# Routing in four chunks, and per-graph experts on column halves with weights fetched per graph

## The diff under test

The routing has four chunks of 3, 4, 5 and 4 groups. The rows of the first two, again seven groups, feed the first 49 items; the scatter of these rows begins at group 7 and not at 10, with 3, 3, 3, 3, 4, 4, 4, 4 tiles a group. The routing's steps are spread over more groups of the first stage, and VectorE's and GpSimd's normalisation work for finished groups moves by one group. In the last stage the per-graph expert stands two rounds behind the graph layers; its two graphs of a tile write partitions 0 to 63 and 64 to 127 with 64-column operands, and the matrix of each graph (eight of 256 KB a group) is fetched from DRAM into one of two slots once the choice is known. The zeroed operand and the register loads on TensorE are gone.

```diff
-CHUNK_G = (7, 6, 3)
+CHUNK_G = (3, 4, 5, 4)
+CHUNKS = len(CHUNK_G)
-FG = CHUNK_G[0]
+FIRST = 2
+FG = sum(CHUNK_G[0:FIRST])
...
-        n3z = c(GT * KD * 2 * P, "p (j k g n) -> p j k g n", j=GT, k=KD, g=2)
+        n3T = c(2 * GT * KD * P, "p (s j k n) -> p s j k n", s=2, j=GT, k=KD)
-        we_sb = c(E1 * KD * D)
+        we_sb = c(2 * GT * 2 * KD * D, "p (s j b k n) -> p s j b k n", s=2, j=GT, b=2, k=KD)
...
-        SCATTER_FROM = 10
-        UNITS = 5
-        TILES_BEFORE_LOAD = (8, 6, 6, 4, 0, 0)
-        ROUTE_AT = (8, 14)
+        SCATTER_FROM = 7
+        UNITS = (3, 3, 3, 3, 4, 4, 4, 4, 0)
+        TILES_BEFORE_LOAD = (8, 4, 4, 4, 0, 0)
+        ROUTE_AT = (4, 8, 13)
...
+            def load_we(g):
+                sp.wait_ge(expert_ready, g.n + 1)
+                sp.sem_inc(sp_held, 1)
+                wait(sp, out_mm, 2 * (g.n - 1))
+                sp.sem_inc(sp_held, 1)
+                for j in range(GT):
+                    for b in range(2):
+                        e = sp.value_load(expert[b * NODES:b * NODES + 1, g.slot, j:j + 1], min_val=0, max_val=E1 - 1)
+                        sp.dma_start(we_sb[:, g.slot, j, b], we[ds(e, 1), :, :].rearrange("e (k p) n -> p (e k) n", p=P)
+                                     ).then_inc(we_in[g.slot], 16)
+
-            def stage_c(nxt2, nxt, prev):
+            def stage_c(nxt2, nxt, prev, prev2):
                 def body(h, par):
                     if nxt:
                         load_adj_c(At(h, par, 1))
+                    if prev:
+                        load_we(At(h, par, -1))
+                    if prev2:
+                        store_out(At(h, par, -2))
                     if nxt2:
                         load_c(At(h, par, 2))
-                    if prev:
-                        store_out(At(h, par, -1))
...
             def graph_expert(g, pair):
 
-                pe.wait_ge(expert_ready, g.n + 1)
+                pe.wait_ge(we_in[g.slot], 16 * 2 * GT * (g.used + 1))
+                pe.wait_ge(n3T_ready, 2 * g.n + pair + 1)
                 wait(pe, ysum_done, 2 * (g.n - 1) + pair + 1)
-                pe.sem_inc(pe_held, 1)
                 for j in range(2):
-                    for b in range(2):
-                        e = pe.value_load(expert[b * NODES:b * NODES + 1, g.slot, 2 * pair + j:2 * pair + j + 1],
-                                          min_val=0, max_val=E1 - 1)
-                        for k in range(KD):
-                            mm = pe.matmul(bank[6 + pair][:, j * D:(j + 1) * D], n3z[:, 2 * pair + j, k, b],
-                                           we_sb[:, ds(e * (KD * D) + k * D, D)],
-                                           start=(b == 0 and k == 0), stop=(b == 1 and k == KD - 1))
+                    for k in range(KD):
+                        for b in range(2):
+                            rows = slice(b * NODES, (b + 1) * NODES)
+                            mm = pe.matmul(bank[6 + pair][rows, j * D:(j + 1) * D],
+                                           n3T[:, g.slot, 2 * pair + j, k, rows], we_sb[:, g.slot, 2 * pair + j, b, k],
+                                           start=(k == 0), stop=(k == KD - 1))
                 mm.then_inc(out_mm, 1)
...
-            def stage_c(cur, prev):
+            def stage_c(cur, prev, prev2):
...
                     if prev:
                         graph_logits(gp)
+                    if prev2:
+                        graph_expert(gpp, 0)
                     if cur:
                         times_adj(g, 2)
                         times_w(g, 2, (0,))
                     if prev:
                         spread_gate(gp)
+                    if prev2:
+                        graph_expert(gpp, 1)
                     if cur:
                         times_w(g, 2, (1,))
-                    if prev:
-                        graph_expert(gp, 0)
-                        graph_expert(gp, 1)
```

More of the change, by code:

```diff
@@ L40 @@
 E1 = 16
-CHUNK_G = (7, 6, 3)
+CHUNK_G = (3, 4, 5, 4)
+CHUNKS = len(CHUNK_G)
 CHUNK_T = tuple(GT * n for n in CHUNK_G)
-CHUNK_T0 = tuple(sum(CHUNK_T[0:i]) for i in range(3))
+CHUNK_T0 = tuple(sum(CHUNK_T[0:i]) for i in range(CHUNKS))
 HT = max(CHUNK_T)
-FG = CHUNK_G[0]
+FIRST = 2
+FG = sum(CHUNK_G[0:FIRST])
 XS = 7
@@ L50 @@
 MOST_PAD = E0 * (P - 1) // P
-FI = 2 * CHUNK_T[0] - MOST_PAD
+FI = 2 * GT * FG - MOST_PAD
 ITEMS = 2 * TILES + MOST_PAD
@@ L343, in program @@
         ys_out = [sem(f"ys_out{s}") for s in range(2)]
-        we_in = sem("we_in")
-        n3z_zeroed = sem("n3z_zeroed")
+        we_in = [sem(f"we_in{s}") for s in range(2)]
         x2_in = [sem(f"x2_in{s}") for s in range(2)]
@@ L370, in program @@
         n3T_mm = sem("n3T_mm")
-        n3z_ready = sem("n3z_ready")
+        n3T_ready = sem("n3T_ready")
         m_done = sem("m_done")
@@ L549, in body @@
                         load_adj_c(At(h, par, 1))
+                    if prev:
+                        load_we(At(h, par, -1))
+                    if prev2:
+                        store_out(At(h, par, -2))
                     if nxt2:
                         load_c(At(h, par, 2))
-                    if prev:
-                        store_out(At(h, par, -1))
-                return body
[L556 to L560, removed]
+                return body
+            straight(0, 1, stage_c(True, False, False, False))
+            straight(1, 2, stage_c(True, True, True, False))
+            straight(2, 4, stage_c(True, True, True, True))
+            looped(sp, 4, GROUPS - 2, stage_c(True, True, True, True))
+            straight(GROUPS - 2, GROUPS - 1, stage_c(False, True, True, True))
+            straight(GROUPS - 1, GROUPS + 1, stage_c(False, False, True, True))
+            straight(GROUPS + 1, GROUPS + 2, stage_c(False, False, False, True))
             sp.wait_ge(out_out, 16 * GROUPS)
@@ L657, in _ @@
             for g in range(GROUPS):
-                if g + 2 < GROUPS:
-                    rsqrt_x(g + 2)
+                if g >= 2:
+                    rsqrt_x1(g - 2)
                 if 1 <= g <= 6:
@@ L666, in _ @@
                     load_raw(2)
-                if g == SCATTER_FROM - 1:
                     load_for_scatter(0)
                     load_for_scatter(1)
[L670 to L674, removed]
+                now = UNITS[g - SCATTER_FROM] if g >= SCATTER_FROM else 0
+                for u in range(now):
+                    if unit == 0:
+                        rsqrt_x(g + 2)
+                        pool.wait_ge(routed, 1)
+                    elif unit == CHUNK_T0[1]:
+                        rsqrt_x(g + 2)
+                        pool.wait_ge(routed, 2)
+                    elif u == 2 and unit > CHUNK_T0[1] + 2 and g + 2 < GROUPS:
+                        rsqrt_x(g + 2)
+                    elif u == 2 and 2 < unit < CHUNK_T0[1]:
+                        rsqrt_x(g + 2)
                     scatter(unit // GT, unit % GT)
                     unit += 1
+                if not now and g + 2 < GROUPS:
+                    rsqrt_x(g + 2)
             for unit in range(unit, GT * FG):
                 scatter(unit // GT, unit % GT)
+            rsqrt_x1(GROUPS - 2)
             rsqrt_x1(GROUPS - 1)
             unit = GT * FG
-            pool.wait_ge(routed, 2)
+            pool.wait_ge(routed, 3)
             for q, tiles in zip(range(2, E0), TILES_BEFORE_LOAD):
@@ L687, in _ @@
                 prepare(q, q, q % 2)
-            assert unit == CHUNK_T0[2]
-            pool.wait_ge(routed, 3)
+            assert unit == CHUNK_T0[3]
+            pool.wait_ge(routed, 4)
             for unit in range(unit, TILES):
@@ L728, in body @@
                         gather_y(At(h, par, 2))
+                    if nxt:
+                        norm2(At(h, par, 1))
                     if prev:
                         gather_be(At(h, par, -1))
-                    if nxt:
-                        norm2(At(h, par, 1))
                     if cur:
@@ L819, in _ @@
                 copy_zv(GT * g)
+                for part in range(CHUNKS - 1):
+                    if g == ROUTE_AT[part] + 1:
+                        route_exp_of(part, 0)
+                    elif g == ROUTE_AT[part] + 2:
+                        route_exp_of(part, 2)
                 copy_xnT(2 * g + 1)
@@ L825, in _ @@
                     exp_w(g - 1)
[L826 to L830, removed]
                 copy_zv(GT * g + 2)
@@ L834, in _ @@
                     norm_x(g + 1, 1)
-                if g in ROUTE_AT:
-                    route_exp_of(ROUTE_AT.index(g), 1)
+                if g - 1 in ROUTE_AT:
+                    route_exp_of(ROUTE_AT.index(g - 1), 1)
                 copy_zv(GT * g + 3)
@@ L872, in _ @@
             straight(2, 6, stage_f(True, True, True))
-            route_exp_of(2, 0)
+            route_exp_of(3, 0)
             straight(6, 8, stage_f(True, True, True))
-            route_exp_of(2, 1)
+            route_exp_of(3, 1)
             straight(8, 10, stage_f(True, True, True))
```

(147 more changed lines are left out.)

32 lines of the change are left out of this document (10 added, 22 removed).

## The computation

```python
x = x + attention(_layernorm(x), adj)     # w = q . (adj @ k), softmax over a graph's nodes, times v
x = x + sparse_experts(_layernorm(x))     # 8 experts, the best 2 of each token, F = 512
x = x + gcn3(_layernorm(x), adj)          # three layers adj @ (x @ W) + b, relu between
x = x + graph_expert(_layernorm(x))       # one of 16 experts for each graph:
#   scores = softmax(mean(x, axis=1) @ Wg + bg);  idx = argmax(scores);  gate = scores[idx]
#   y = x @ We[idx] + be[idx];  result = gate * y
```

## Baseline

| | before |
|---|---|
| median of 3 runs | 1467.93 us (1462.27 to 1469.23) |
| profiled execution, its own time | 1464.79 us |
| its span | 1463.1 us |
| TensorE busy | 1323.7 us, 90% |
| VectorE busy | 788.9 us, 54% |
| GpSimd busy | 631.5 us, 43% |
| ScalarE busy | 526.0 us, 36% |
| DMA moved | 192.79 MB, mean 132 GB/s |
| TensorE busy from 250 to 300 us | 17.16 us, granted clock 0.62 |

### Its profile

How to read it: one execution, slowest core, us unless ns; L and a number is a source line. 1 busy time by engine, 2 the same in 40 slices (tenths; PEclk the granted TensorE clock), 3 DMA queues, 4 the chain that set the end, 5 groups by cost and what they waited for, 6 DMA issues and landing times.

```text
span 1463.1 us, 28080 instructions
## 1 busy us (share of the span) xinstructions
PE 1323.7 (90%) x7186; PEld 1072.3 (73%) x7187; DVE 788.9 (54%) x2158; ACT 526.0 (36%) x1113; POOL 631.5 (43%) x777
## 2 busy tenths in 40 slices
PE   6998986298789996999999999995899999999996
PEld 4565553187678885888888988884777777777784
DVE  2678767256744442444444444443666666666663
ACT  3566543243123231232323232322443443443441
POOL 2552368716653386033203320015555655655522
PEclk9999998599899998999999999997999999999998
DMA  9375455526564567564324431112343333443312
GB/s 294 111 224 158 148 175 182 182 88 200 164 189 165 159 207 216 166 191 147 97 97 140 140 97 53 55 60 76 87 112 86 104 114 85 107 109 85 108 33 58
DMA packets 151090, 192.79 MB, mean 132 GB/s; under 512 B 31361, under 2 KB 124289, under 8 KB 151041
## 3 DMA queue, kind: packets, MB, share of 16 engines
q0 software_dynamic: 41728, 100.69, 23.9%
q1 hardware_dynamic: 109312, 91.53, 20.4%
HBM read 129.64 MB, written 62.52 MB: 131 GB/s over the span
## 4 chain that ended last, share of the span: by engine, by line
PE 50%; POOL 4%; issue 3%; DVE 2%; ACT 2%; DMA 1%; DVEq 0%; ACTq 0%; POOLq 0%; SPq 0%
PE bank L1085 24%; PE bank L1175 10%; PE bank L1213 5%; PE bank L1161 5%; PE bank L1109 3%; POOL work L718 2%; PE bank L1077 1%; POOL work L709 1%; ACT work L886 1%; PE bank L1185 1%; ACT xg L911 1%; DVE work L1717 1%; POOL rstd L579 1%; DMA work<-xs_dram 0%; DVE work L1615 0%
## 5 line engine op out<-in xcount | busy, mean ns | idle before, releaser
L850 ACT ACTIVATE hsT_hi<-bank 128x512 fp32r<-128x512 f32 x135 | 80.8, 598 | 381.5 <-PE bank L1109 381.5
L1640 DVE TENSOR_TENSOR work<-bank,work 128x512 f32<-128x512 f32 x135 | 93.4, 692 | 181.7 <-PE bank L1085 92.0
L1085 PE MATMUL bank<-w_hi,xsT_hi 128*128 x540 | 182.8, 420 | 0.0
L1175 PE MATMUL bank<-gw_sb,work 128*128 128x256 f32 x768 | 180.7, 385 | 0.9 <-ACT work L906 0.9
L1085 PE MATMUL bank<-w_lo,xsT_hi 128*128 x540 | 171.5, 399 | 0.0
L1085 PE MATMUL bank<-w_hi,xsT_lo 128*128 x540 | 169.2, 395 | 0.0
L630 POOL DMA_DIRECT2D w_hi<-in_w x48 | 35.5, 753 | 301.0 <-PE bank L1085 299.3
L1175 PEld LDWEIGHTS bank<-gw_sb,work 128*128 128x128 f32 x768 | 141.3, 190 | 19.2 <-ACT work L906 1.1
L709 POOL DMA_INDIRECT work<-ys_dram,slot_now x128 | 125.8, 983 | 47.8 <-issue 34.1
L606 POOL DMA_INDIRECT xs_dram<-xg,slot_now x128 | 126.0, 984 | 38.9 <-issue 33.5
L1213 PE MATMUL bank<-work 128*128 x512 | 138.5, 405 | 4.2 <-issue 2.9
(11 more groups left out here) (186 smaller groups left out, 2336.6 us busy)
## 6 DMA issues: line engine op xcount, KB each, us to landing
work<-in_w POOLq DMA_DIRECT2D x48, 512.0 KB, 4.7
w_hi<-in_w POOLq DMA_DIRECT2D x48, 512.0 KB, 5.3
work<-xs_dram SPq DMA_DIRECT2D x135, 128.0 KB, 2.1
ys_dram<-work SPq DMA_DIRECT2D x135, 128.0 KB, 1.7
work<-in_x SPq DMA_DIRECT2D x16, 512.0 KB, 5.3
x_dram<-work SPq DMA_DIRECT2D x16, 512.0 KB, 3.1
n_dram<-work SPq DMA_DIRECT2D x16, 512.0 KB, 4.0
xg<-n_dram POOLq DMA_DIRECT2D x16, 512.0 KB, 4.5
```

The costliest lines, as they stand in the source:

```text
L1085: mm = pe.matmul(to, a[:, k * P:(k + 1) * P], w[:, ds(w_columns + k * n, n)], start=(a is hi and w is w_hi and k == 0), stop=(a is lo and ...
L1175: mm = pe.matmul(bank[2 + pair][:, j * D:(j + 1) * D], hT[:, 2 * pair + j, k], gw_sb[:, layer, k], start=(k == 0), stop=(k == KD - 1))
L1640: dve.tensor_tensor(h_sb[:, i.slot], bank[4 + i.slot][:, :], g_sb[:, i.slot], ALU.mult).then_inc(h_done, 1)
```

## Forecast, written ahead of the run

The prediction took TensorE to bound the last stage at 27.4 us a group. 15 us won at the border plus 25 in the rounds, less 6 for the drain, made 34 us, so 1434 us, range 1392 to 1474 us.

## Timing with the edit

Run time went up by 7.4%.

The kernel became slower: median 1573.62 us (1566.84 to 1579.18, 4 runs) against 1465.10 us (1461.32 to 1469.23, 4 runs) for the kernel before, a ratio of 1.0738, 95% interval 1.068 to 1.0796. That is 108.5 us. The profiled execution took 1576.02 us, its span is 1574.4 us.

The account below looks back on a forecast made before the run.

Parts of the forecast that it names:

- The border: Between attention stage and sparse experts: most of 24.6 us wait goes, 11.9 us stall grows to about 22; 15 us won.
- The halves: Last stage, per-graph experts: matmuls with half the columns and no register loads; if both halves overlap, 8.8 us become about 4.
- the last stage, bound by TensorE at 27.4 us a group: Last stage: TensorE's work sets the round; 25.7 us a group expected, 1.7 us times 15, about 25 us won.
- VectorE's tail: Last stage: VectorE's work at a group's end, once hidden by the experts, now delays the next group; no size given.
- The x2 load behind the fetches: Last stage: the next x2 load stands behind matrix fetches that start late in the round; no size of its own.
- The weight of the fetches: Last stage: each group fetches 2 MB of matrices, an estimated 7 us alone and 10 to 12 beside the gathers.
- The drain: End of the last stage, behind the last group: longer with the new order, 6 us lost.
- The strongest other side: Last stage: halves do not overlap, weight fetch holds TensorE, rounds of 29 us, 1485 us; chance of slower 0.13.

## Looking back

### Why the prediction was wrong

The prediction was 1434 us, in a range of 1392 to 1474 us: 15 us won at the border of the first two stages, 25 us won in the rounds of the last one, 6 us lost in its drain. Measured were 1573.6 us against 1465.1 us. The whole loss of 108.5 us, and more, is in the last stage: with the routing part alone the kernel took 1439.0 us, 0.9852 of before, so the per-graph expert part costs about 130 us on top (the full change stands at 1.0738 of before, and 0.0886 of 1465 us is 130), and the rounds of a group grew from 27.4 to 35.8 us. The main cause is the new order of work in a round: TensorE is left idle for about 8.6 us in front of the transposes of x3 (what the three graph layers return, which the gate and the per-graph expert take normalised), and the expert matmuls that used to fill this time now lengthen the round elsewhere. Without any fetch of matrices after the second group the kernel still took 1529.2 us, 90 us above the routing part alone. The second cause, about 41 us, is the load for x2 (what the graph layers start from, two groups ahead), which stands behind the fetches of the matrices on SyncE.

- **The border.** The forecast said that the rows of the first seven groups would be scattered inside the first stage, that TensorE's wait of 24.6 us would go and that the later one of 11.9 us would grow to about 22 us, for 15 us net. The first went, the second became 22.0 us, and the routing part alone gained 20 us (1439.0 us against 1459.0 us in the same session). The mechanism was right. The forecast's own terms, 24.6 us and 5 us of half clock won against 10 us lost, add up to 19.6 us and not to 15 (it said that most of the 24.6 us goes). That they meet the 20 us so well is partly luck: the trace also has the last gate matmul of the first stage starting at 238.2 us and not at 248.2 us, and new waits of 5.0 and 3.5 us at the border, and the forecast counted neither.
- **The halves.** The forecast said that two 64-column matmuls would overlap and 8.8 us become about 4. One lot takes 1.9 us where it took 4.2 to 4.4 us; 16 matmuls of 128 columns without register loads took 3.6 us. Right. The Trainium skill, TensorEngine Tiling (Array Packing), Key Properties, says that tiles of the array work independently, and the trace agrees.
- **The step that failed: "the last stage, bound by TensorE at 27.4 us a group".** From it the forecast took that 4.8 us less of expert matmuls would shorten the round, to 25.7 us with 3.1 us given back to all else. TensorE was 97.7% busy there (1200 to 1300 us of the kernel before), but its work was not the bound. With the old order and half of the expert matmuls left out, 5.2 us less a round, the kernel became 0.018 of the time of before slower than with the routing part alone, and not faster, with rounds of 29.6 us. TensorE stood idle for these 5.2 us until the next x2 was normalised, which waits for GpSimd's scales behind four bias gathers, and then ran at half its clock, which cost about 3 us. So the round is a loop over the engines, and the experts filled TensorE's idle time in it: in the kernel before they ended within 0.4 us of that normalisation.
- **What the new order did to the loop.** The change moved the experts, 3.9 us now, in between the graph layers, where the loop runs through them, and left nothing in their old place. From the end of the last graph layer to the transposes of x3 it takes 14 us on VectorE, GpSimd and ScalarE, of which TensorE has work for 5.5 us (133.1 us of idle time in all in front of these transposes). The layers behind them take the rest, and begin at half clock. Without fetches after the second group the rounds were still 32.8 us. Moving the same matmuls into the idle time brought 2.2 us a round, and computing x3's scales ahead of four bias gathers 2.7 us. The trace shows that the change had also made this tail longer: before it x3's scales were ready 8.2 us after VectorE took up the last layer, and in the kernel without fetches 12.0 us, as VectorE finishes an older group first and the gathers wait for that. The forecast had the words for it, that VectorE's tail "now delays the next group", and gave it no number of its own.
- **The x2 load behind the fetches.** The forecast named this too and priced it within a round of 25.7 us. Issuing eight fetches with a register load each took SyncE 10.8 us, and the x2 load behind them 8.2 us more to land. With only the x2 load put ahead of the fetches the kernel stood at 1.0461 of before and not at 1.0738, about 41 us less than the full change. This is shown by the run. The Trainium skill, DMA: Bandwidth & Descriptors, Queues, rings and completion order, says that each DMA engine takes descriptors in ring order, and the landing time fits: 7.6 us in the median behind the fetches, 3.9 us ahead of them.
- **The weight of the fetches.** The forecast feared 2 MB a group, 10 to 12 us beside the gathers. What took that long was SyncE's issue of the eight, 10.8 us; one landed 4.0 us in the median after its issue. It did not matter by itself in the steady rounds: the kernel without the fetches (1.0477 of before) and the kernel with them behind x2 (1.0461) agree within their intervals.
- **The drain.** The forecast gave 6 us. It grew by 33.4 us. TensorE waits 15.8 us there for the last group's matrices, and 8.6 and 13.8 us for x3's normalisation in the last two groups, where the kernel before has no wait for it; the shares were not separated by a run.
- **The strongest other side.** It was given as halves that do not overlap, with TensorE held by the fetches, and 1485 us. The side was the right one to name, the mechanism and the size were not: the halves overlap, and TensorE waits for a matrix once only.

The sum that the runs support, in shares of the time of before: routing part -0.015; x2 behind the fetches +0.028; the rest, +0.061, is the order of the last stage and the longer drain. How much of this rest is the idle time itself, the half clock behind it, the longer tail and the drain was not separated. Not run were a version with VectorE's old order and one with the x2 load first and a shorter tail together.

### What to carry to other kernels

A TensorE that is 98% busy in a steady loop can still be only the filler of a latency loop as long as the round. Before work on it is made cheaper or moved, follow one round from the result back to the same result and ask what stood beside it. A kernel with half of that work left out settles it: here it became slower. And a load that the next round needs belongs ahead of bulk fetches on the issuing engine: here their issue alone took 10.8 us a round, and only moving the load won 41 us.

### What the runs showed of the hardware

- A fetch with an address from a register costs SyncE about 1.33 us: eight of them ran from 1312.0 to 1322.8 us, of which 0.38 us each is the DMA instruction and 0.44 to 0.47 us the row of the register load.
- Idle time costs twice. After 8.6 us without work TensorE's 8 transposes of x3 took 1.97 us in the new kernel, and 1.04 us in the old one, where it had been busy before them. In the view by stretches of one round of the new kernel the granted clock (third number from the end) is at 0.50, 1.2 of 2.4 GHz, in the idle time and behind it; the work starts at 1290.4 us, and the clock is back at 1.00 from 1296 us:

```profile
1285.00:1290.00 5.00, 0.00 (x0) 0.00 (x0) 0.00 (x0) 1.77 (x4) 3.57 (x8) 0.50 0.84 219
1290.00:1293.00 3.00, 2.57 (x12) 2.58 (x13) 0.00 (x0) 2.11 (x5) 2.19 (x3) 0.50 1.05 366
1293.00:1296.00 3.00, 3.00 (x19) 2.90 (x18) 0.01 (x1) 1.51 (x3) 2.29 (x3) 0.73 1.10 323
1296.00:1300.00 4.00, 3.90 (x27) 2.92 (x27) 4.00 (x9) 0.00 (x0) 2.74 (x3) 1.00 0.39 114
```

  With half of the expert matmuls left out of the old order, the same effect made a kernel with less work slower than one with more: 5.2 us idle, then a granted clock of 0.50 for 6 us, and 3.0 us more up to the transposes of x3.
- Column halves: 16 instructions of 64 columns in 1.9 us, against 3.5 us for 16 of 128 columns and the same 256-element stream (a graph layer of the old kernel). A weight load took 137 ns for 64 columns and 192 ns for 128.
